# A search for the sixteen best pair sums with neither list sorted beyond eight

**Profiler page.** The page is one execution under the profiler, slowest core; times in us unless marked ns, Lnnn a source line. Parts: engine busy times, 40 slices in busy tenths (PEclk is TensorE's granted clock), DMA queues, the critical chain, the costliest instruction groups (busy, mean ns, idle before and its releaser), DMA issues.

```text
span 869.9 us, 19155 instructions
## 1 busy us (share of the span) xinstructions
PE 804.9 (93%) x4531; PEld 614.1 (71%) x4531; DVE 640.1 (74%) x3425; ACT 705.2 (81%) x1239; POOL 386.3 (44%) x507
## 2 busy tenths in 40 slices
PE   5896899989867899999999999988999999999997
PEld 5332555756425678888888888866788888888886
DVE  3456566872057289999999999922999999999982
ACT  3786363455586899999999999868999999999996
POOL 1100005413121356656656557623566566565652
PEclk9998999999987999999999999999999999999999
DMA  8000000000000000000000000000000000000000
GB/s 216 1 0 0 0 1 0 0 1 0 0 0 1 1 1 5 5 6 3 3 6 3 3 6 5 5 7 0 2 5 8 3 3 6 3 3 6 3 4 10
DMA packets 13976, 7.23 MB, mean 8 GB/s; under 512 B 1372, under 2 KB 13808, under 8 KB 13936
## 3 DMA queue, kind: packets, MB, share of 16 engines
q1 hardware_dynamic: 13936, 6.78, 2.9%
HBM read 4.68 MB, written 2.10 MB: 8 GB/s over the span
## 4 chain that ended last, share of the span: by engine, by line
PE 79%; DVE 8%; ACT 7%; issue 3%; DMA 1%; SPq 1%; POOL 0%; DVEq 0%; ACTq 0%; POOLq 0%
PE ps L514 25%; PE ps L511 14%; PE ps L704 11%; PE ps L710 9%; PE ps L746 6%; PE ps L655 3%; PE ps L679 2%; PE ps L681 2%; PE ps L680 2%; ACT arena L864 1%; ACT arena L868 1%; DVE arena L1112 1%; PE ps L603 1%; DMA arena<-in_x 1%; PE ps L647 1%
## 5 line engine op out<-in xcount | busy, mean ns | idle before, releaser
L514 PE MATMUL ps<-ident,arena 128*128 128x128 f32 x1933 | 295.4, 275 | 9.2 <-DMA arena<-in_x 8.9
L514 PEld LDWEIGHTS ps<-ident,arena 128*128 128x128 f32 x1933 | 243.5, 142 | 51.4 <-issue 8.4
L979 ACT ACTIVATE arena<-ps,arena 128x512 f32<-128x512 f32 x384 | 276.8, 721 | 1.9 <-PE ps L710 1.6
L972 ACT ACTIVATE arena<-ps,arena 128x512 bf16<-128x512 f32 x384 | 274.3, 715 | 2.5 <-PE ps L704 1.8
L704 PE MATMUL ps<-sel,att_lo 128*128 128x512 f32 x384 | 192.5, 502 | 1.2 <-ACT arena L979 0.7
L439 POOL TENSOR_TENSOR arena<-arena 128x512 f32<-128x512 f32 x128 | 131.6, 1050 | 105.4 <-DVE arena L1266 100.2
L710 PE MATMUL ps<-arena,neg_ident 128*128 128x512 bf16 x384 | 146.9, 383 | 8.2 <-ACT arena L972 8.2
L1334 DVE SCALAR_TENSOR_TENSOR arena<-ps,arena 128x512 f32<-128x512 f32 x128 | 95.8, 749 | 48.8 <-PE ps L511 48.3
L448 POOL TENSOR_TENSOR arena<-arena 128x512 f32<-128x512 f32 x64 | 81.8, 1278 | 90.8 <-DVE arena L1334 90.8
L704 PEld LDWEIGHTS ps<-sel,att_lo 128*128 128x128 f32 x384 | 73.2, 191 | 18.7 <-ACT arena L979 13.0
L746 PEld LDWEIGHTS ps<-up,arena 128*128 128x128 f32 x512 | 76.1, 191 | 8.3 <-DVE arena L1341 2.0
(11 more groups left out here) (188 smaller groups left out, 1417.8 us busy)
## 6 DMA issues: line engine op xcount, KB each, us to landing
arena<-in_x SPq DMA_DIRECT2D x4, 512.0 KB, 6.2
out<-arena SPq DMA_DIRECT2D x32, 64.0 KB, 1.6
arena<-in_table_down SPq DMA_DIRECT2D x1, 512.0 KB
arena<-in_ffn_wq SPq DMA_DIRECT2D x1, 512.0 KB, 7.1
w<-in_W SPq DMA_DIRECT2D x2, 256.0 KB, 6.0
up<-in_table_up SPq DMA_DIRECT2D x1, 512.0 KB, 6.7
wsq<-in_squares SPq DMA_DIRECT2D x1, 320.0 KB
arena<-in_keys SPq DMA_DIRECT2D x2, 64.0 KB
```

Source lines behind the costliest of these rows:

```text
L514: return mm(dst, src, idn, is_transpose=True, start=start, stop=stop, skip_group_check=True)
L972: f(pen[n % 2], ps[:, n % RING, :], ACT.Relu, bias=cutb[q][:, h:h + 1], scale=-BIG).then_inc(S["a_pen"], 1)
L979: f(mexp[n % 2], ps[:, n % RING, :], ACT.Exp, bias=nbias[q][:, h:h + 1]).then_inc(S["a_exp"], 1)
```

**Old kernel.**

| | before |
|---|---|
| median of 3 runs | 869.21 us (867.1 to 870.94) |
| the profiled execution | 871.65 us, its span 869.9 us, mean granted TensorE clock 0.973 of full speed |
| busy: PE, PEld, DVE, ACT, POOL | 804.9, 614.1, 640.1, 705.2, 386.3 us |
| chain that ended last | PE 79%, DVE 8%, ACT 7%, issue 3% |

**Reference program.**

```python
sx, ix = jax.lax.top_k(sim[0], TOPK)      # TOPK = 16 of 32
sy, iy = jax.lax.top_k(sim[1], TOPK)
all_scores = (sx[..., :, None] + sy[..., None, :]).reshape(B, N, HEADS, TOPK * TOPK)
scores, pk = jax.lax.top_k(all_scores, TOPK)
...
h = jax.nn.gelu(h, approximate=False) * jax.nn.softmax(scores, axis=-1)
```

**Change tried.** The y list is no longer sorted beyond its best eight. Candidates are now all 32 x scores with the best y, all 32 y scores (the best eight among them replaced) with the best x, and the 19 sums of the inner pairs: 83 a head in place of 66. Only the best y must be left out of the y row, since its sum with the best x stands in the x row already; in the code `ybest` holds the best y and seven values that match nothing, and takes the place of the list of eight in the replacing pass. The bound on the size of y comes from the sixteenth sum in place of the sixteenth y, so it moves from `pair_sums` to `cuts`.

```diff
-PAIRS = [(0, 1, 1, 15), (1, 1, 1, 7), (2, 1, 1, 4), (3, 1, 1, 3), (4, 1, 1, 2), (5, 3, 1, 1)]
-NCAND = KEYS + sum(na * nb for _, na, _, nb in PAIRS)
+PAIRS = [(1, 1, 1, 7), (2, 1, 1, 4), (3, 1, 1, 3), (4, 1, 1, 2), (5, 3, 1, 1)]
+NCAND = 2 * KEYS + sum(na * nb for _, na, _, nb in PAIRS)
...
-            def drop8(t, q):
+            def best_y(t, q):
+                step.settle(dve)
+                step.mark(v.tensor_copy(ybest[:, :, 0:1], top[q][:, :, 1, 0:1]))
+
+            def x_sums(t, q):
+                v.tensor_tensor(cand[:, :, 0:KEYS], sim[q][:, :, 0, :],
+                                top[q][:, :, 1, 0:1].broadcast_to([P, FH, KEYS]), ALU.add)
+
+            def drop_y(t, q):
                 step.settle_apart(dve, passed)
-                heads(lambda h: v.match_replace(out=rest[:, h, :], in_to_replace=top[q][:, h, 1, 0:8],
+                heads(lambda h: v.match_replace(out=rest[:, h, :], in_to_replace=ybest[:, h, :],
                                                 in_values=sim[q][:, h, 1, :], imm_value=LOWEST))
-
-            def next8(t, q):
-                step.settle_apart(dve, passed)
-                heads(lambda h: v.max(top[q][:, h, 1, 8:16], rest[:, h, :]))
 
             def pair_sums(t, q):
                 step.settle(dve)
-
-                v.scalar_tensor_tensor(out=ymag, in0=top[q][:, :, 1, 15], scalar=-1.0, in1=top[q][:, :, 1, 0],
-                                       op0=ALU.mult, op1=ALU.max)
-                v.tensor_tensor(cand[:, :, 0:KEYS], sim[q][:, :, 0, :],
-                                top[q][:, :, 1, 0:1].broadcast_to([P, FH, KEYS]), ALU.add)
-                at = KEYS
+                v.tensor_tensor(cand[:, :, KEYS:2 * KEYS], rest,
+                                top[q][:, :, 0, 0:1].broadcast_to([P, FH, KEYS]), ALU.add)
+                at = 2 * KEYS
                 for a0, na, b0, nb in PAIRS:
...
-                step.mark(v.tensor_tensor(xlow, top[q][:, :, 1, 0], best[:, :, 15], ALU.subtract))
+                step.mark(v.tensor_tensor(low, top[q][:, :, :, 0], best[:, :, 15:16].broadcast_to([P, FH, 2]),
+                                          ALU.subtract))
...
-                step.mark(v.tensor_tensor(xmag, xlow, top[q][:, :, 0, 0], ALU.max))
+                v.tensor_tensor(xmag, low[:, :, 1], top[q][:, :, 0, 0], ALU.max)
+                step.mark(v.tensor_tensor(ymag, low[:, :, 0], top[q][:, :, 1, 0], ALU.max))
...
                 if more:
-                    drop8(nxt, r)
+                    best_y(nxt, r)
+                    x_sums(nxt, r)
+                    drop_y(nxt, r)
                 d_cut(t, q, 0)
-                if more:
-                    next8(nxt, r)
                 if not first:
                     times_hidden(t - 1, r, 1, t0)
...
                 if not grp:
+                    step.mark(v.memset(ybest, HIGHEST))
...
-                    for stage in (drop8, next8, pair_sums, pairs8, pairs_drop8, pairs_next8, cuts):
+                    for stage in (best_y, x_sums, drop_y, pair_sums, pairs8, pairs_drop8, pairs_next8, cuts):
```

More of the change, by code:

```diff
@@ L71 @@
 LOWEST = -3.0e38
+HIGHEST = 3.0e38
 SLACK = 2.0 ** -21
@@ L229, in program @@
         sim = [wk(512).rearrange("p (h s k) -> p h s k", h=FH, s=2) for _ in range(2)]
-        top = [wk(256).rearrange("p (h s k) -> p h s k", h=FH, s=2) for _ in range(2)]
+        top = [wk(128).rearrange("p (h s k) -> p h s k", h=FH, s=2) for _ in range(2)]
+        ybest = wk(FH * 8).rearrange("p (h k) -> p h k", h=FH)
         rest = wk(FH * KEYS).rearrange("p (h k) -> p h k", h=FH)
@@ L237, in program @@
         smax = best[:, :, 0]
-        xlow, xmag, ymag, mag, zsum, lnz = (wk(FH) for _ in range(6))
+        low = wk(FH * 2).rearrange("p (h s) -> p h s", h=FH)
+        xmag, ymag, mag, zsum, lnz = (wk(FH) for _ in range(5))
         tau, cutb, nbias, xshift = ([wk(FH) for _ in range(2)] for _ in range(4))
```

**Outcome.** The edit cost 1.2% of the run time.

| | before | changed |
|---|---|---|
| median of 4 runs | 870.08 us (867.1 to 872.49) | 879.41 us (878.07 to 882.3) |
| ratio | | 1.0122, 95% interval 1.0092 to 1.0151 |
| the profiled execution, its span | 871.65, 869.9 us | 878.35, 876.6 us |
| mean granted TensorE clock | 0.973 | 0.982 |
| busy DVE, ACT, POOL | 640.1, 705.2, 386.3 us | 659.1, 704.3, 393.3 us |

The changed kernel is slower by 1.2%: 9.3 us between the two medians, 10.6 us by the ratio.

The account below looks back on a forecast made before the run. The prediction took a ring of TensorE's fill, VectorE's passes and ScalarE to bound each tile. About 0.5 us of later work became 0.38 us a tile, thirty times, 11.4 us: 880.6 us, range 871 to 886.

Parts of the forecast that it names:

- closed ring: Tile loop: TensorE's fill, VectorE's passes, ScalarE, TensorE wait in turn with almost no slack; each tile grows 0.3 to 0.5 us.
- The work taken away: Before VectorE's second `d_cut`: dropping `next8`'s eight searches, 0.83 us, only lengthens the 0.32 us wait for TensorE.
- the extra small operation: One more operation in `cuts`, like the 0.15 us one but partly overlapped; with wider passes about 0.5 us later.
- a weight load that waits 0.22 us: TensorE's fill, three microseconds after ScalarE runs without a gap: waits 0.22 us for the exponential ScalarE has just ended.
- The widening: After the second `d_cut`: seventeen more values in eight heads and three VectorE passes, 1.07 ns a value, cost 0.44 us.
- the step down to 0.38 us: Per tile: about 0.5 us later for the sum of weights, growth put at 0.3 to 0.5 us, counted as 0.38 us.
- TensorE's own stream as the limit: Tile loop: TensorE's matmuls set the pace, ScalarE makes up the delay, time stays 869 us; within 0.5% had chance 0.19.

**Why the prediction was right, and where its terms were off.**

The forecast was 880.6 us, by way of a closed ring; measured were 879.41 us. The main cause of the loss is the width of VectorE's three candidate passes, 83 columns a head in place of 66, on a ring of dependences that sets the pace of each tile: TensorE's fill, VectorE's second `d_cut` and the passes behind it, ScalarE's logarithm of the sum of weights, TensorE again. With the passes of the changed kernel cut back to 66 columns, and all its other edits kept, the kernel took 868.52 us, 0.9992 of the time of before (0.996 to 1.0024). With 17 idle columns added to the kernel before and nothing else, the 29 tiles of the loop that can be compared took 8.34 us longer; the whole change made them 9.21 us longer.

**The work taken away brings almost nothing.** The prediction said that the eight searches of `next8`, 0.83 us a tile, lie ahead of VectorE's second `d_cut` (the cut from here on), where it waits for TensorE anyway. Nearly so. The kernel before without them took 867.27 us, 0.9973 of its time (0.9948 to 0.9998): VectorE's busy time fell by 21.5 us, the run time by some 2.3 us, the 29 tiles by 1.52 us. What came back in them is mostly 0.1 us in every second tile of the first of the two groups of 16 tiles, the gap discussed under the extra small operation. But the gain didn't all lengthen the wait at the cut: that rose by about 0.3 us, and about as much went into another wait for TensorE.

**The ring is closed, with almost no slack.** This was the step that all hung on, and it held. From ScalarE's logarithm to the next cut took 8.1 and 8.2 us in alternate tiles, in the kernel before and in every kernel with passes as wide or wider. So in these kernels whatever lengthened the way from cut to logarithm lengthened the tile: with 17 more columns by 0.27 us, with 34 more by 0.60 us, and the 29 tiles by 8.34 and 17.69 us. One reading was off: the prediction saw the ring close in a weight load that waits 0.22 us "three microseconds" behind the logarithm. That load comes 3.97 us behind it and waits 0.22 us in both kernels; the wait that grew, from 0.21 to 0.39 us, is at an earlier load, 2.62 us behind the logarithm. Below the width of before the ring has more than one limit: with the passes narrowed to 49 columns the way fell by 0.2 to 0.3 us, the tile by 0.17 us only, as the other part rose.

**The widening was counted too dear.** The prediction counted 0.44 us a tile for three passes; the way grew by 0.27 us. Each search pass did grow by about the 0.15 us foreseen (eight searches 1.12 to 1.26 us), but the first lies ahead of a copy that waits for TensorE's turned scores. That copy began 1.91 us after the cut before the change (507.27 and 505.36 us in the timeline) and 1.92 us after it (505.83 and 503.91 us): the growth of the first pass went into that wait.

```profile
507.27 0.69 DVE L1327 CAST att_lo<-ps 128x512 fp32r<-128x512 f32 x1
```

Between 380 and 560 us the copy's idle time fell from 1.1 to 0.0 us:

```profile
L1327 DVE CAST att_lo<-ps 128x512 fp32r<-128x512 f32 x22 | 15.1, 686 | 1.1
```

is its row of before (line, form, count, busy us, mean ns, idle us ahead of it), and this its row in the changed kernel:

```profile
L1333 DVE CAST att_lo<-ps 128x512 fp32r<-128x512 f32 x21 | 14.4, 684 | 0.0
```

The last two passes paid in full, about 0.14 us each.

**The extra small operation** was taken at somewhat under 0.1 us. In the changed kernel it delays what follows by 0.08 or 0.09 us (the pair at 510.59 and 510.66 us, and the next search at 510.74 us in place of some 510.66 us). In the second group of 16 tiles this shows in every tile: 8.26 us from cut to logarithm in the kernel before became 8.34 us in the changed kernel with passes of 66 columns. But in the first group the kernel before had a gap of 0.1 us in every second tile that the changed kernel has not: from the subtraction of the gaps to the next search 0.28 us in one tile, 0.19 us in the other.

```profile
511.35 0.28 DVE L1291 TENSOR_TENSOR arena<-arena 128x120 f32<-128x120 f32 x1
511.63 0.29 DVE L1245 MAX8 arena<-arena 128x8 f32<-128x32 f32 x2
```

is the slow kind in the kernel before. So in that group the operation shows in every second tile only: 8.36 and 8.26 us became 8.63 and 8.63 us, 0.27 and 0.37 us more, where the second group has 0.36 us more in every tile. With the passes cut back to 66 columns all tiles had about 8.35 us, with `next8` taken out of the kernel before all had 8.26 us. Why that gap comes, and why either edit takes it away, isn't settled.

**The sum.** Forecast were 0.38 us a tile, thirty times, 11.4 us; measured 9.21 us in 29 tiles, 0.32 us each, and for the whole kernel 9.3 us by the medians or 10.6 us by the ratio (8.0 to 13.1 by its interval). That the total came so near is in part luck: the terms added up to about 0.5 us a tile, which would have been 15 us, and the step down to 0.38 us was taken without a row behind it. The wait ahead of the copy, which the prediction didn't name, took up about as much. The rest beside the loop may be the change of group, 2.3 us longer in this profile, but it isn't shown to come from the change.

**The rival, TensorE's own stream as the limit, falls.** It leaned on a TensorE that counts as busy all the time. It counts so in the slower kernel as well (65.99 of 66 us from 432 to 498 us), and with the passes of the kernel before narrowed to 49 columns that kernel ran at 0.9924 of its time (0.9888 to 0.9961), which a TensorE at its limit wouldn't allow.

**A rival that came up in the trace falls too.** The change makes the sums of the x scores with the best y earlier than before; there they meet GpSimd's products and can take 1.28 us in place of 0.42 us. Moved away from them, they took 0.42 us in every tile and the kernel 879.03 us, as slow as the changed kernel (ratios to before 1.0094 and 1.0122, whose intervals overlap). A copy ahead of them that also meets the products stayed in place there; it took 0.76 to 1.07 us in place of 0.17 us in every tile between 381 and 547 us of the changed kernel with passes of 66 columns too, which was as fast as the kernel before.

**What to carry to other kernels.**

Ask of each microsecond that an edit adds or takes away which wait stands next behind it on its own engine. Here 0.83 us taken away ahead of a wait were worth some 0.05 us a tile; of 0.42 us added behind it, a second wait took up one pass's growth, and the other 0.27 us cost all their length. Where three engines look nearly full, follow one tile round (who waits for whom, and for how long) and measure the two parts of the ring from run to run: the part that stays the same tells where the added time went.

**What was not expected of the hardware.**

In the changed kernel a VectorE copy of 8 elements a partition (best y of each head) took about 1.05 us in every second tile, and 0.17 us in most of the others. In the slow tiles it starts 0.03 us after a GpSimd product of two inputs, which takes about as long:

```profile
481.95 2.31 POOL L442 TENSOR_TENSOR arena<-arena 128x512 f32<-128x512 f32 x2
481.98 1.05 DVE L1253 COPY arena<-arena 128x8 f32<-128x8 f32 x1
...
482.94 0.41 DVE L1256 TENSOR_TENSOR arena<-arena 128x256 f32<-128x256 f32 x1
```

In four of the other tiles, all in the first group, the copy starts 0.03 us ahead of the product, and the x sums behind it meet the product and take the delay, 1.28 us for work of 0.41 us:

```profile
498.70 0.17 DVE L1253 COPY arena<-arena 128x8 f32<-128x8 f32 x1
498.73 2.23 POOL L442 TENSOR_TENSOR arena<-arena 128x512 f32<-128x512 f32 x2 [0.16 <-issue]
498.78 1.28 DVE L1256 TENSOR_TENSOR arena<-arena 128x256 f32<-128x256 f32 x1
```

In the second group the x sums of such tiles start 0.03 to 0.10 us ahead of the product and take 0.42 us: what starts first isn't held. The eight-way searches and replacements kept their pace beside the products: eight searches at 504.58 us took 1.26 us beside them, and 1.26 us at 508.81 us, when they were over, a replacement 0.17 us either way. By the Trainium skill's "GPSIMD Engine Reference", section "1. Specifications", GpSimd shares its SBUF interfaces with VectorE and contends with VectorE's instructions that have two SBUF inputs or run in a two-port mode; the x sums have two such inputs, so the trace agrees there. The copy has one, and no run here shows in which mode it ran. Either way a small operation can be held for a whole operation of GpSimd: about 0.9 us a time here, and without a cost to this kernel, since VectorE still waited 0.36 to 0.48 us for TensorE at the cut behind it (386 to 537 us), and 0.37 us or more in the second group.
